# Adding the residual by VectorE instead of by identity products, ahead of a LayerNorm

**Profiler page.** The page is one execution under the profiler, slowest core; times in us unless marked ns, Lnnn a source line. Parts: engine busy times, 40 slices in busy tenths (PEclk is TensorE's granted clock), DMA queues, the critical chain, the costliest instruction groups (busy, mean ns, idle before and its releaser), DMA issues.

```text
span 160.2 us, 2710 instructions
## 1 busy us (share of the span) xinstructions
PE 149.0 (93%) x1017; PEld 138.5 (86%) x1017; DVE 136.5 (85%) x230; ACT 109.3 (68%) x183; POOL 5.1 (3%) x22
## 2 busy tenths in 40 slices
PE   6599999999979999979999979999999999979990
PEld 6599999998959999959999959999999979956780
DVE  6983997999979999888999978997969997474974
ACT  3057813987596799778598769498596997147860
POOL 6000000000000000000000000000000000000023
PEclk9959999999999999999999999999999999999997
DMA  4999999999999999967778970049900000000002
GB/s 91 335 422 408 269 404 426 428 418 423 426 421 423 416 423 398 375 282 251 290 248 313 347 324 5 2 110 264 207 12 0 2 4 0 0 0 4 0 0 98
DMA packets 5826, 37.13 MB, mean 232 GB/s; under 512 B 1044, under 2 KB 1622, under 8 KB 2390
## 3 DMA queue, kind: packets, MB, share of 16 engines
q1 hardware_dynamic: 5593, 36.77, 61.8%
q10 hardware_dynamic: 221, 0.20, 0.5%
HBM read 36.52 MB, written 0.39 MB: 230 GB/s over the span
## 4 chain that ended last, share of the span: by engine, by line
PE 82%; DVE 9%; DMA 4%; ACT 2%; issue 1%; SPq 0%; DVEq 0%
PE bank L359 17%; PE bank L356 17%; PE bank L365 17%; PE bank L403 6%; DMA shared<-ef 4%; DVE xhat L940 3%; PE bank L481 3%; PE bank L386 2%; PE bank L589 2%; PE bank L593 2%; PE bank L585 2%; PE bank L346 2%; PE bank L392 2%; DVE stats L930 1%; PE bank L691 1%; PE bank L552 1%
## 5 line engine op out<-in xcount | busy, mean ns | idle before, releaser
L985 DVE TENSOR_TENSOR w_lo<-ring,w_hi 128x1152 fp32r<-128x1152 f32 x52 | 68.8, 1351 | 1.9 <-ACT w_hi L756 1.8
L756 ACT CAST w_hi<-ring 128x1152 fp32r<-128x1152 f32 x52 | 58.7, 1158 | 8.1 <-PE bank L365 4.4
L356 PE MATMUL bank<-w_hi,aggT_hi 128*128 128x384 f32 x84 | 19.9, 344 | 0.0
L359 PE MATMUL bank<-w_lo,aggT_hi 128*128 128x384 f32 x84 | 19.3, 338 | 0.0
L365 PE MATMUL bank<-w_hi,aggT_lo 128*128 128x384 f32 x84 | 19.0, 341 | 0.0
L356 PE MATMUL bank<-w_hi,nodesT_hi 128*128 128x384 f32 x72 | 18.0, 358 | 0.0
L359 PE MATMUL bank<-w_lo,nodesT_hi 128*128 128x384 f32 x72 | 16.5, 337 | 0.0
L365 PE MATMUL bank<-w_hi,nodesT_lo 128*128 128x384 f32 x72 | 16.4, 335 | 0.0
L359 PEld LDWEIGHTS bank<-w_lo,aggT_hi 128*128 128x128 f32 x84 | 14.9, 188 | 0.4 <-DVE w_lo L985 0.4
L356 PEld LDWEIGHTS bank<-w_hi,aggT_hi 128*128 128x128 f32 x84 | 14.7, 188 | 0.5 <-ACT aggT_hi L722 0.5
L365 PEld LDWEIGHTS bank<-w_hi,aggT_lo 128*128 128x128 f32 x84 | 14.7, 188 | 0.1
(11 more groups left out here) (153 smaller groups left out, 224.1 us busy)
## 6 DMA issues: line engine op xcount, KB each, us to landing
ring<-wstream SPq DMA_DIRECT2D x26, 1152.0 KB, 10.2
ring<-wo SPq DMA_DIRECT2D x1, 2304.0 KB, 13.2
shared<-ef SPq DMA_DIRECT2D x4, 512.0 KB, 7.7
we_sb<-we SPq DMA_DIRECT2D x1, 768.0 KB, 6.3
x_sb<-x SPq DMA_DIRECT2D x1, 384.0 KB, 6.4
out<-ring SPq DMA_DIRECT2D x3, 128.0 KB, 1.7
small<-small_in ACTq DMA_DIRECT2D x1, 161.0 KB, 5.8
brow<-bias_p SPq DMA_DIRECT2D x6, 6.0 KB
```

The lines of the kernel that those rows point to most:

```text
L356: pe.matmul(bank[:, 0:HF], his[i], w_hi[:, js, i, :], start=start and i == 0, stop=False)
L359: pe.matmul(bank[:, 0:HF], his[i], w_lo[:, js, i, :], start=False, stop=False)
L756: nc.scalar.copy(w_hi[:, j % JSLOTS, :, :], ring[:, g % SLOTS, part * JU:(part + 1) * JU, :]).then_inc(hi_ready, 1)
L985: V.tensor_tensor(w_lo[:, j % JSLOTS, :, :], ring[:, g % SLOTS, part * JU:(part + 1) * JU, :], w_hi[:, j % JSLOTS, :, :].bitcast(F32), ALU ...
```

**Old kernel.**

| | before |
|---|---|
| time, median of 3 runs | 161.49 us |
| time of the profiled execution | 162.04 us |
| its span in the profile | 160.2 us |
| PE (TensorE matmul) busy | 149.0 us (93%) |
| DVE (VectorE) busy | 136.5 us (85%) |
| ACT (ScalarE) busy | 109.3 us (68%) |
| PE busy from 119 to 132 us | 12.97 of 13.00 us |
| PE busy from 132 to 140 us | 8.00 of 8.00 us |
| PE busy from 140 to 145 us | 4.14 of 5.00 us |
| granted TensorE clock from 119 to 145 us | 1.00 |
| granted TensorE clock from 145 to 160.2 us | 0.93 |

**Reference program.**

```python
def _L0_gnn_ref(...):
    ...                                   # three message-passing layers give nodes
    attn = jnp.einsum('hnm,mhd->nhd', probs, v).reshape(n, D)
    attended = attn @ Wo.T + bo
    return nodes + attended

h = jnp.maximum(_layernorm(x, axis=-1), 0.0)
x = x + _L0_gnn_ref(h, ...)               # this sum is x1
h = jnp.maximum(_layernorm(x, axis=-1), 0.0)
x = x + _L1_gnn_ref(h, src, dst, ...)
```

**Patch.** The sum `xn` of `nodes` and `x` was made by VectorE ahead of `wo_low(0)`, and TensorE put it into each bank by a product with the identity. Now VectorE makes it behind `wo_low(3)`, each bank starts with the bias product, and VectorE adds `xn` to each complete bank, with the result in `x1` in SBUF. The statistics and `xhat` are taken from `x1` in SBUF, and the two copies of the banks to `x1` behind the normalisation are gone.

```diff
             def start_out(half):
 
                 pe.wait_ge(exp_ready, half + 1)
-                pe.wait_ge(xn_ready, 1)
-                pe.matmul(banks[6 + half][:, 0:HF], ident[:], xn[:, half * HF:(half + 1) * HF],
-                          start=True, stop=False)
-                bias(banks[6 + half], "o", half * HF)
+                bias(banks[6 + half], "o", half * HF, start=True)
@@
             low(j0 + 10)
             low(j0 + 11)
             tops(1)
-            dve.wait_ge(nodes_ready, 2 * (L + 1))
-            V.tensor_tensor(xn[:], nodes[:], x_sb[:], ALU.add).then_inc(xn_ready, 1)
             wo_low(0)
             divide(1)
             attn_low(0)
@@
             wo_low(2)
             attn_low(1)
             wo_low(3)
+            dve.wait_ge(nodes_ready, 2 * (L + 1))
+            V.tensor_tensor(xn[:], nodes[:], x_sb[:], ALU.add).then_inc(xn_ready, 1)
 
 
             for half in range(2):
                 hs = slice(half * HF, (half + 1) * HF)
                 dve.wait_ge(wo_used, 3 + half)
-                link(stats_half(half, banks[6 + half][:, 0:HF]))
+                dve.wait_ge(xn_ready, 1)
+                V.tensor_tensor(x1[:, hs], banks[6 + half][:, 0:HF], xn[:, hs], ALU.add).then_inc(x1_ready, 1)
+                dve.wait_ge(x1_ready, 1 + half)
+                link(stats_half(half, x1[:, hs]))
             aggregate_stats()
-            normalise(1 + L, [banks[6][:, 0:HF], banks[7][:, 0:HF]])
-            for half in range(2):
-                V.tensor_copy(x1[:, half * HF:(half + 1) * HF], banks[6 + half][:, 0:HF]).then_inc(x1_ready, 1)
+            normalise(1 + L, [x1[:, 0:HF], x1[:, HF:D]])
```

**Effect.** Change in run time: -0.44%.

| | before | after |
|---|---|---|
| time, median of 16 runs each | 161.59 us | 160.75 us |
| lowest and highest | 161.17 to 162.17 us | 160.37 to 161.45 us |
| time of the profiled execution | 162.04 us | 161.28 us |
| its span | 160.2 us | 159.4 us |
| granted TensorE clock, 139 to 145 us | 1.00 | 1.00 |

The ratio is 0.9956, with a 95% interval of 0.9945 to 0.9967: the change takes off 0.4%, by the ratio 0.71 us of 161.59 us. The forecast was 160.9 us, in a range from 160.3 to 161.6 us.

The account below looks back on a forecast made before the run. TensorE was taken to bound the kernel until the last pass of Wo, then a serial VectorE and ScalarE chain. Terms -0.87 + 0.57 - 0.3, about -0.6 us, gave 160.9 us, range 160.3 to 161.6 us.

Parts of the forecast that it names:

- That not all of TensorE's 1.30 us comes back, since VectorE's division holds the transposes: Second probabilities' transposes: start and last pass of Wo about 0.87 us earlier, TensorE idle for the other 0.4 us.
- The wait of 0.57 us for the division in the profile of before: Ahead of the second probabilities' transposes: the trace already shows TensorE's next work waiting 0.57 us for VectorE's division.
- The moved sum is hidden behind TensorE's last chunk: Behind the last low part: sum of 0.95 us, first half's addition and statistics should fit in TensorE's last chunk.
- The addition costs 0.55 us ahead of the second half's statistics: Behind the last pass of Wo: one addition of a bank and SBUF takes 0.55 us; statistics stay at 0.58 us.
- Xhat from SBUF gives back 0.3 us: Xhat's three pieces: 384 columns took 671 ns from a bank, 476 ns from SBUF, so about 0.3 us back.
- The slower ways: Before xhat: first half delayed past the last chunk, or TensorE's pause costs clock; 0.5 to 1 us more; slower: 0.08.

**Why the prediction came out as it did.**

The main cause of the 0.71 us (ratio 0.9956) is that the transposes of the second softmax start 0.85 us earlier. That start is the later of two arrivals, TensorE's queue and VectorE's division, and the change brought both forward: two identity products left the queue, and the sum of `x` and `nodes` no longer stood ahead of the division. Either alone does little. With the products gone but the sum back at its old place the kernel took 161.83 us, a ratio of 1.0019 to before, and TensorE idled 1.35 us ahead of the transposes. With the sum moved but two unused products put back it took 161.24 us, a ratio of 0.9987 (0.9970 to 1.0003). The products' own wait for the sum was no cause: in the trace of before the sum had ended at 127.26 us, and the first product started at 127.99 us.

Below, times behind "attend" are counted from the start of the products of attention with `v`, a point ahead of anything the change does to TensorE. Point by point:

- **That not all of TensorE's 1.30 us comes back, since VectorE's division holds the transposes.** Right, and right in size: 0.87 us was forecast, the traces show 0.85 us, with 0.47 us of idle TensorE where 0.4 us was forecast. All of it reached the end of the last pass of Wo, as forecast (11.78 us behind attend for 12.63 us). The price of 0.65 us for one identity product fits a rule of the Trainium skill, "FP8 and Floating Point Precision", section TensorE Precision Notes, that true fp32 takes four passes through the array. The trace agrees: in the chain the bf16 bias product of the same 384 columns took 0.16 us, a quarter.
- **The wait of 0.57 us for the division in the profile of before.** It was read as a sign that the division is close behind; it was more. It is the idle time of the weight load, while the products themselves stood still for only 0.03 us; the first weights of the transposes could no longer be loaded under the bias product. With the unused products in the queue and the division early, they were, and the last pass of Wo ended 0.29 us earlier than before. So the 0.85 us are 0.29 us that the earlier division buys alone, and 0.56 us that the missing products add to it. The 0.29 us rest on one trace of each kernel; the three kernels with both parts of the change have the same 11.78 us from attend to the last pass, and the two with the old place of the sum have 12.63 and 12.64 us.
- **The moved sum is hidden behind TensorE's last chunk.** Right at the end, but the margin was given wrongly. The last low part of Wo was put about 1.3 us ahead of the second bank's completion, as far as the wording tells; in the trace of before it ended at 137.22 us and the second bank at 139.74 us, which is 2.52 us. In 1.3 us the sum, the first addition and its statistics (0.95 + 0.56 + 0.56 us) would not have fitted. In the kernel after the sum ended 0.46 us after the first bank was complete, and VectorE was through with that half 0.38 us ahead of the second bank (138.40 against 138.78 us).
- **The addition costs 0.55 us ahead of the second half's statistics** (0.57 us in the forecast's sum). Right: 0.57 us in the chain of waits, and the statistics took 0.57 us behind it where 0.58 us was forecast. With `x` plus `nodes` left out, and statistics and `xhat` taken from the banks as before, the kernel took 160.64 us, a ratio of 0.9947, which is the gain of 0.86 us before this price is paid.
- **Xhat from SBUF gives back 0.3 us.** The mechanism was right, the size low: 0.40 us. The forecast's own rows give more: 671 less 476 ns are 195 ns for 384 columns, and the three pieces have 768 columns together, so 0.39 us. With the addition written back into the bank, `xhat` took 1.45 us for its three pieces, as before, against 1.06 us from SBUF. That kernel's time, at a ratio of 1.0000 with an interval of 0.9972 to 1.0029, could not show 0.40 us; the rows do.
- **The slower ways** (the first half late, TensorE's clock lower for its longer pause) did not come in the profiled execution. The price of 0.5 to 1 us that the forecast put on them was worked out from no row. TensorE paused 1.10 us ahead of the turns of `xhat` instead of 0.59 us, and its granted clock stayed at 1.00, 2.4 GHz, from 139 to 156 us. Over the 16 executions the mean granted clock lay between 0.984 and 0.999; the two at 0.984 took 161.34 and 161.45 us, and where the clock fell in them isn't known.

The sum was -0.87 + 0.57 - 0.3 = -0.6 us; the traces give -0.85 + 0.58 - 0.40 = -0.67 us (0.58 us is what the stretch from the last pass of Wo to the start of `xhat` grew by, from 1.46 to 2.04 us) and the runs -0.71 us by the ratio. The step that was off in size is the return from reading `xhat` in SBUF, 0.40 us for 0.3 us. The medians lie 0.84 us apart, of which the traces can't place the last 0.17 us.

**What to carry to other kernels.**

Where an engine that is always busy waits for another one shortly behind its queue, price the removal of its work as the later of two arrivals, and ask what stands ahead of the other engine's result: here 1.30 us of products were worth nothing alone and 0.56 us once the division came early, and the early division alone was worth 0.29 us. An addition behind the last product can be cheaper than products ahead of it, if it writes to SBUF and what follows reads its operand faster there (here 0.58 us less the 0.40 us that come back); of its two halves only the last is on the path.

**What the runs showed of the hardware.**

- VectorE's `tensor_scalar` in fp32 runs at twice the rate from SBUF: from 128 to 384 columns its time grew from 411 to 671 ns with a bank as source (1.02 ns a column) and from 345 to 474 ns with SBUF (0.50 ns a column). The Trainium skill says so in "VectorE: DVE Perf Modes", section Mode 2×_2P — use both read ports for one tensor: fp32 `tensor_scalar` gets two results a cycle from SBUF alone, since PSUM has one read port, and `tensor_tensor` doesn't. The traces agree on both: an addition of two operands took 558 ns from a bank and SBUF for 384 columns and 949 ns from SBUF alone for 768, so 384 columns more took 391 ns, 1.02 ns a column, and two operands in SBUF don't double the rate.
- The statistics of 384 columns took 560 ns from SBUF and 560 to 562 ns from a bank: nothing is won there by the place of the source.
- An addition that reads a bank and writes the same bank took 566 ns, against 558 ns into SBUF.
- The four transposes took 0.44 us of the chain when their operand was ready before TensorE came to them and their first weights were loaded under the product ahead, but 0.66 us when the weight load had to wait for the operand: here the wait also cost the overlap, 0.22 us.
